# Tap order, lead of the turned samples, six tents, and a two-row table in a two-layer deformable convolution

## The edit

The sampling of layer 0 goes through the taps column by column (ky fastest) in place of row by row; the rows of positions, the row weights and the filters are picked by `tap_of`. There are six tent buffers in place of four. ACT copies a tap's turned samples two units later than before (after the second unit of the next tap in place of the fourth of the present one), and PE weighs them one unit later. The table of layer 1 has two rows per entry, the pixel and the one below; a gather of 2 KB reads two entries that lie side by side, and its index counts elements in place of entries. `norm1` writes the table in four stores per image in place of eight.

```diff
-TENTS = 4
+TENTS = 6
+def tap_of(m):
+    return m % 3 * 3 + m // 3
...
-            return (0, WIN) if slow else REACH[s // GP // 3 - 1]
+            return (0, WIN) if slow else REACH[s // GP % 3 - 1]
...
-                                row = d["px_pos"][ds(st, 1), DG * k:DG * (k + 1)].rearrange("a (g h) n -> h a g n", h=2)[h]
+                                row = d["px_pos"][ds(st, 1), DG * tap_of(k):DG * (tap_of(k) + 1)].rearrange("a (g h) n -> h a g n", h=2)[h]
...
-                        nc.tensor.matmul(ps_o[:], w_dcn[:, k % K], samp_t[:, k % 2], start=(k % K == 0),
+                        nc.tensor.matmul(ps_o[:], w_dcn[:, tap_of(k % K)], samp_t[:, k % 2], start=(k % K == 0),
...
-                        ky = s // GP // 3 - 1
+                        ky = s // GP % 3 - 1
...
                         if l % GP == 0:
                             turn_over(l // GP - 2)
-                        if l % GP == 1:
+                        if l % GP == 2:
                             weigh(l // GP - 3)
...
-                        if l % GP == GP - 1:
-                            copy_turned(l // GP - 2)
-                        if not slow and s == 16 and not (opens and item == 0):
+                        if l % GP == 1:
+                            copy_turned(l // GP - 3)
+                        if not slow and s == 20 and not (opens and item == 0):
                             store(items * i + item - 1, n if item else n - 1, (item - 1) % STRIPS)
...
-                        wts = by_row(row_w[:, j], slow)[:, COMBOS * s:COMBOS * (s + 1)]
+                        own = tap_of(s // GP) * GP + s % GP
+                        wts = by_row(row_w[:, j], slow)[:, COMBOS * own:COMBOS * (own + 1)]
...
-                        if not slow and l % STEPS == 9 and not (opens and l < STEPS):
+                        if not slow and l % STEPS == 11 and not (opens and l < STEPS):
                             add_arm(items * i + l // STEPS - 1)
...
+    d["columns"] = nc.dram_tensor("columns", (B * TW * TW + 2, 2, C), F32, kind="Internal").ap()
...
                     for y in range(2):
-                        for x in range(2):
-                            for r in range(2):
-                                rows = table[r + 1 - y:r + 1 - y + H].rearrange("(t q) x k c -> q x t k c", q=2)
-                                pool.dma_start(rows[0, 1 - x:1 - x + W, :, 2 * y + x], turned[r * W:(r + 1) * W, j]).then_inc(table_st, 16)
+                        for r in range(2):
+                            rows = table[r + 1 - y:r + 1 - y + H].rearrange("(t q) x k c -> q x t k c", q=2)
+                            pool.dma_start(rows[0, 1:1 + W, :, y], turned[r * W:(r + 1) * W, j]).then_inc(table_st, 16)
...
-            table = d["table"].rearrange("b y x k c -> (b y x) (k c)")
+            table = d["columns"].rearrange("(n x) k c -> n (x k c)", x=2)
...
-                                            bass.IndirectOffsetOnAxis(index[:, j, q:q + 1], 0)).then_inc(got_ld[g], 16)
+                                            bass.IndirectOffsetOnAxis(index[:, j, q:q + 1], 1)).then_inc(got_ld[g], 16)
...
-                lk.link(nc.vector.tensor_scalar(index[:, j], flat[:], base[:, ds(st, 1)], None, ALU.add))
+                lk.link(nc.vector.tensor_scalar(index[:, j], flat[:], base[:, ds(st, 1)], float(2 * C), ALU.add, ALU.mult))
...
-                        ins = nc.vector.tensor_tensor(wts[:, j, 2 * y + x], a[:, 0], b[:, 1], ALU.mult)
+                        ins = nc.vector.tensor_tensor(wts[:, j, 2 * x + y], a[:, 0], b[:, 1], ALU.mult)
```

More of the change, by code:

```diff
@@ L670 @@
 ADDS = {NEAR: (True, False, True)}
+def tap_of(m):
+    return m % 3 * 3 + m // 3
 def adds_before(l):
-    return sum(ADDS[REACH[m % STEPS // GP // 3 - 1][1]].count(True) for m in range(l) if pool_sums(m % STEPS, False))
+    return sum(ADDS[REACH[m // GP % 3 - 1][1]].count(True) for m in range(l) if pool_sums(m % STEPS, False))
 def units_before(l, slow, on_pool):
@@ L1086, in turn @@
                             heights(items * i + item + 1, (item + 1) % 2, items // 2 * i + (item + 1) // 2 + 1, s)
-                        if l % GP == GP - 1:
-                            copy_turned(l // GP - 2)
-                        if not slow and s == 16 and not (opens and item == 0):
+                        if l % GP == 1:
+                            copy_turned(l // GP - 3)
+                        if not slow and s == 20 and not (opens and item == 0):
                             store(items * i + item - 1, n if item else n - 1, (item - 1) % STRIPS)
                     if slow:
+                        copy_turned(taps - 3)
                         copy_turned(taps - 2)
@@ L1111, in body @@
                     copy_turned = tap_steps(B, False)
+                    copy_turned(-3)
                     copy_turned(-2)
@@ L1244, in sem, with columns_of @@
             return keep[-1]
+        def columns_of(n):
+            own = d["columns"][ds(n * TW * TW, TW * TW)]
+            return own.rearrange("(y x) k c -> y x k c", x=TW)
         g_avg, ident = sb("n_gavg", [C, C]), sb("n_ident", [C, C])
         w1, b1 = sb("n_w1", [C, K, C]), sb("n_b1", [C, 1])
-        zeros = sb("n_zeros", [TW, 4 * C])
+        zeros = sb("n_zeros", [TW, 2 * C])
         x1 = sb("n_x1", [C, 2, HW])
@@ L1453, in _ @@
             with pool.Fori(0, B) as n:
-                table = d["table"][ds(n, 1)].rearrange("a y x k c -> (a y) x (k c)")
+                table = columns_of(n).rearrange("y x k c -> y x (k c)")
                 for e in (0, TW - 2, TW - 1):
                     pool.dma_start(table[e], zeros[:]).then_inc(zero_st, 16)
+                for e in (0, TW - 1):
                     pool.dma_start(table[1:TW - 2, e], zeros[0:TW - 3]).then_inc(zero_st, 16)
@@ L1462, in _ @@
                     pool.dma_start(y_rows[64:128, r], zeros[0:64, 0:W]).then_inc(zero_st, 16)
-            pool.wait_ge(zero_st, 16 * 10 * B)
+            pool.dma_start(d["columns"][B * TW * TW:].rearrange("e k c -> e (k c)"), zeros[0:2]).then_inc(zero_st, 16)
+            pool.wait_ge(zero_st, 16 * (9 * B + 1))
             with pool.Fori(0, B // 2) as i:
@@ L1474, in _ @@
                     pool.dma_start(y_rows[:, W:W + HW], y1[:, j].rearrange("p s n -> p (s n)")).then_inc(y1_st, 16)
-                    table = d["table"][ds(n, 1)].rearrange("a y x k c -> (a y) x k c")
+                    table = columns_of(n)
                     for y in range(2):
-                        for x in range(2):
-                            for r in range(2):
-                                rows = table[r + 1 - y:r + 1 - y + H].rearrange("(t q) x k c -> q x t k c", q=2)
-                                pool.dma_start(rows[0, 1 - x:1 - x + W, :, 2 * y + x], turned[r * W:(r + 1) * W, j]).then_inc(table_st, 16)
+                        for r in range(2):
+                            rows = table[r + 1 - y:r + 1 - y + H].rearrange("(t q) x k c -> q x t k c", q=2)
+                            pool.dma_start(rows[0, 1:1 + W, :, y], turned[r * W:(r + 1) * W, j]).then_inc(table_st, 16)
                     pool.wait_ge(h1_st, 16 * n + 16)
@@ L1484, in _ @@
                     pool.sem_inc(y1_stored, 1)
-                    pool.wait_ge(table_st, 128 * n + 128)
+                    pool.wait_ge(table_st, 64 * n + 64)
                     pool.sem_inc(turned_free, 1)
```

## The computation

```python
# layer 0 (in 8 groups of channels; also masked)
py = hh + ky + off_y;  px = ww + kx + off_x          # ky = k // 3 - 1, kx = k % 3 - 1
val = (v00 * w00 + v01 * w01 + v10 * w10 + v11 * w11) * mask
x = x + relu(einsum('bgckhw,ogck->bohw', val, wr) + b) + feat_arm
# layer 1, on h = groupnorm(x)
sampled = v00*(1-ly)*(1-lx) + v01*(1-ly)*lx + v10*ly*(1-lx) + v11*ly*lx
d_out = einsum('bckhw,ock->bohw', sampled, w) + b
out = batchnorm(conv3x3(relu(batchnorm(conv3x3(h, w1, b1))), w2, b2))
x = x + relu(d_out + out)
```

## The kernel as it stood

| | |
|---|---|
| median of 3 runs | 8662.09 us (8614.59 to 8669.53) |
| the profiled execution | 8664.62 us |
| its span | 8662.8 us |
| PE busy | 6836.2 us (79%) |
| DVE busy | 6552.6 us (76%) |
| POOL busy | 5298.3 us (61%) |
| ACT busy | 4915.5 us (57%) |
| DMA | 1687.67 MB, mean 195 GB/s |

### Profiler output for the unedited kernel

One profiled execution on the slowest core, in us unless ns is written; L12 is line 12 of the kernel. 1 busy time (PEld: TensorE's weight loads), 2 busy tenths in 40 slices (PEclk: granted clock), 3 DMA queues, 4 the chain that ended last, 5 costly groups with the idle time before them and its releaser, 6 DMA issues. The chain is left out here.

```text
span 8662.8 us, 204240 instructions
## 1 busy us (share of the span) xinstructions
PE 6836.2 (79%) x64497; PEld 4399.5 (51%) x64497; DVE 6552.6 (76%) x14322; ACT 4915.5 (57%) x9503; POOL 5298.3 (61%) x6423
## 2 busy tenths in 40 slices
PE   6799889888888888888889776577777777777770
PEld 2488667666666666666666665222222222222220
DVE  7677788888888888888888644577777777777773
ACT  3222188888888888888888411344444444444441
POOL 1100177777777777776777511577777777777770
PEclk8899989999999999999999888788888888888885
DMA  5322287787778787777778688677777777777778
GB/s 220 132 70 71 73 190 179 184 188 174 185 178 189 177 188 177 186 186 175 182 178 183 184 227 220 199 229 232 228 229 231 228 229 231 227 230 231 229 223 320
DMA packets 659711, 1687.67 MB, mean 195 GB/s; under 512 B 77880, under 2 KB 85816, under 8 KB 648512
## 3 DMA queue, kind: packets, MB, share of 16 engines
q1 hardware_dynamic: 404719, 819.38, 38.0%
q0 software_dynamic: 226384, 806.38, 31.7%
q10 hardware_dynamic: 27648, 50.34, 1.6%
HBM read 1425.35 MB, written 250.46 MB: 193 GB/s over the span
## 5 line engine op out<-in xcount | busy, mean ns | idle before, releaser
L1736 POOL DMA_INDIRECT f_got<-table,f_index x2312 | 2276.2, 985 | 745.0 <-issue 731.3
L1813 DVE SCALAR_TENSOR_TENSOR f_samp<-f_got,f_wts,f_samp 128x128 f32<-128x128 f32 x6912 | 1976.4, 348 | 622.9 <-ACT f_samp L1670 460.8
L935 POOL TENSOR_TENSOR s_prodp<-s_prodp 128x384 f32<-128x384 f32 (+1 forms) x2048 | 1494.6, 730 | 834.6 <-DVE s_prodp L1181 621.1
L1012 PEld LDWEIGHTS s_ps_s<-s_fx,s_tent 64*128 64x128 f32 x24576 | 1517.0, 196 | 484.8 <-ACT s_tent L1076 264.7
L1012 PE MATMUL s_ps_s<-s_fx,s_tent 64*128 64x96 f32 x24576 | 1663.6, 286 | 88.0 <-ACT s_tent L1076 52.3
L1071 ACT ACTIVATE s_dist<-s_px,s_jcol 128x512 f32<-128x512 f32 x2304 | 1630.7, 708 | 39.0 <-issue 34.0
L1076 ACT ACTIVATE s_tent<-s_dist 128x512 f32<-128x512 f32 x2304 | 1430.0, 621 | 261.4 <-PE s_ps_s L1017 189.3
L1670 ACT ACTIVATE f_samp<-f_got,f_wts 128x128 f32<-128x128 f32 x2312 | 738.3, 390 | 1208.4 <-DMA f_got<-table,f_index 1173.4
L1181 DVE TENSOR_TENSOR s_prod<-s_ps_s,s_roww 128x768 f32<-128x768 f32 x1280 | 1199.2, 949 | 226.7 <-PE s_ps_s L1012 142.8
L1181 DVE TENSOR_TENSOR s_prodp<-s_ps_s,s_roww 128x768 f32<-128x768 f32 x1024 | 972.2, 949 | 318.1 <-PE s_ps_s L1017 151.1
L1194 DVE TENSOR_REDUCE s_samp<-s_prod 128x128 f32<-128x768 f32 x1280 | 1205.0, 942 | 0.0
(11 more groups left out here) (210 smaller groups left out, 7593.5 us busy)
## 6 DMA issues: line engine op xcount, KB each, us to landing
s_px<-px_pos SPq DMA_DIRECT2D x1152, 512.0 KB, 6.5
table<-n_turned POOLq DMA_DIRECT2D x64, 1024.0 KB, 27.8
f_got<-table,f_index POOLq DMA_INDIRECT x2312, 3.8
o_win<-off SPq DMA_DIRECT2D x66, 330.0 KB, 3.0
f_win<-h SPq DMA_DIRECT2D x65, 330.0 KB, 5.6
s_fx<-fx SPq DMA_DIRECT2D x128, 160.0 KB, 7.4
f_y<-y SPq DMA_DIRECT2D x64, 320.0 KB, 4.3
ym_pos<-o_ym POOLq DMA_DIRECT2D x65, 288.0 KB, 2.4
```

The lines of the kernel that those rows point to most:

```text
L935: nc.gpsimd.tensor_tensor(row(to, wide), row(to, wide), row(by, wide), ALU.add).then_inc(add_s, 1)
L1012: ins = nc.tensor.matmul(at(slice(0, C)), tent[own, l % TENTS, t * 128:(t + 1) * 128], fx[own, j, r0:r0 + count, g:g + CPG], start=True, s ...
L1736: pool.indirect_dma_start(got[:, g, t], None, table, bass.IndirectOffsetOnAxis(index[:, j, q:q + 1], 0)).then_inc(got_ld[g], 16)
L1813: ins = nc.vector.scalar_tensor_tensor(out, src, w, out, ALU.mult, ALU.add)
```

## On the chip

New time over old: 0.9742, so faster.

The change made the kernel faster: 8422.31 us (median of 4 runs, 8395.19 to 8440.82) against 8643.89 us (median of 4 runs of the kernel before, beside them). The ratio is 0.9742, with a 95% interval of 0.9696 to 0.9788.

What follows compares the result with a forecast made beforehand. The prediction took layer 0's sampling as bound by no single engine, with DVE's busy time as the floor. From 8662 us it took 300 (sampling) and 70 (norm phase), giving 8292; it predicted 8290 us, between 8100 and 8480.

Steps and rivals of the forecast that it cites:

- The waits between engines as the bound of the sampling: Layer 0's sampling: no single engine binds; in 3617 us PE, DVE and ACT now and then wait for another over few buffers.
- VectorE's busy time as its floor: Layer 0's sampling: with the waits gone, DVE's busy time is the floor, 537 us below the window's 3617 us.
- That TensorE's stops under "issue" came from its instructions: Sampling: ky = 0 units draw instructions twice as fast, twelve running; their matmuls stood 258 us under "issue"; new order spreads them.
- The lead of ScalarE by six tents and a later copy: Sampling: ACT runs some five units ahead instead of three, so its extra work at a strip's start need not stop PE.
- 300 us from the sampling: Layer 0's sampling: about half of the 537 us goes, 270 us, which over the whole phase (some 4020 us) is 300 us.
- 70 us from the norm phase: Norm phase: 32 of 64 stores of 1 MB vanish, 150 us at most; PE's 239 of 334 us leaves less, 70 us.
- No change in the gather: Gather: keeps its 2 KB per partition and POOL's 985 ns with 315 ns of issue, so no change.
- The way to a slower kernel: Sampling, if ACT had no lead: 576 turn-overs wait for the later copy, 320 us, about 8910 us; slower by over 1%: 0.06.

## Review

### Why the prediction was right, and where its terms were off

The prediction was right: faster by over 1%, and 8422 us within 8100 to 8480, with 8290 named as the likeliest. The width of the range covers it rather than the sum: of the 370 us that the sum took off, 222 came. The main cause of the outcome is the new order of taps. The sampling works in units, 36 to a strip of the image, each one tap for one pair of channel groups; the twelve whose tap has ky = 0 are made of twice as many matmuls as the others. TensorE, on whose results VectorE waits in the sampling, ran out of instructions while these twelve ran in a row, and the new order spreads them. With the order alone the kernel took 8538.5 us against 8651.3 (113 us less), and TensorE's stops in the middle of a unit, each of which ends 1.1 to 2.0 us after a block of 16 KB of instructions has landed by DMA, fell from 242 to 132 us. The halved table alone gave 87 us (8564.4 us), the six tents with the later copy alone 51 us (8600.2 us).

- **The waits between engines as the bound of the sampling: right; VectorE's busy time as its floor: wrong.** The prediction took the phase as bound by no single engine, and counted down to VectorE's busy time. VectorE's work in the phase did not change; its idle time fell from 569 to 424 us and the phase from 3792 to 3645 us. But the prediction's own window has TensorE busy for 3202 us and VectorE for 3080 us of 3617, so TensorE's work was the higher floor, 415 us below and not 537. It did not change either (3347 and 3340 us in the phase).
- **That TensorE's stops under "issue" came from its instructions: right for the larger part.** Of the 284 us before the matmuls of the ky = 0 units, 217 us fall in the middle of a unit, with an instruction block just landed. With three quarters of one bulk load left out, these fell to 17 us. With these units built from half as many matmuls, TensorE had about 100 us more to do, and the kernel was 75 us faster. The other 67 us stand before a unit's first matmul and are nearly all waits for VectorE to free a PSUM buffer; the new order ends these too.
- **The lead of ScalarE by six tents and a later copy: right in kind.** Alone it cut the weight loads' wait for ScalarE's tents from 238 to 149 us. It cost a wait of 42 us of its own: a strip's first weighing waits for the addition of the strip before, which moved two units back.
- **300 us from the sampling: mis-sized; it was 147.** Half of VectorE's idle time was to vanish, a share that the prediction took from no row; a quarter did. Of TensorE's 431 us of idle time before, 242 were stops for instructions, and 114 of these stayed, since blocks still came late, also in the other units. Its other idle time hardly moved (189 to 177 us): the lead alone took it to 128 us, but beside the new order, with which it was 185 us, the lead gained little. The phase was also taken as some 4020 us, where it is 3792 from first to last compute; that is 17 of the 300 us.
- **70 us from the norm phase: a little too small; alone it was 87 us.** The step took TensorE's 239 us of work in 334 us as a floor that leaves little, from a window that covers only a part of the phase (394 us of work in 580). And part of that time was itself made by the stores: GpSimd stood 327 us at their issue and gave other buffers back late, TensorE waited 51 us for that, and its mean granted clock in the phase was 0.82. With half the stores these waits are gone and the clock is 0.89.
- **No change in the gather: right.** 985 ns before, 983 after, with the index in elements; the phase took 3006 and 3004 us.
- **The way to a slower kernel, in which TensorE's turning of the samples waits for ScalarE's later copy: it did not happen.** With the lead alone TensorE's idle time before these matmuls fell, from 44 to 13 us.

### What to carry to other kernels

When several engines wait for each other through short buffers, a wait that goes is worth its length only up to the next wait: with three quarters of one bulk load left out, 223 us of TensorE's stops for instructions went, its other idle time grew by 130 us, mostly waits for GpSimd, and the phase was 110 us shorter. A wait under "issue" need not be one for instructions: see whether it falls in the middle of a run of matmuls that need nothing new, or whether it ends each time just after another engine's instruction. Look at idle time under "issue" in an unrolled stream beside the bytes of the instruction queue and the DMA share; where units with many instructions stand together, spread them among the others before making any of them faster. And an engine that only issues stores can hold up the compute, if it also frees buffers: halving its stores let it give the buffers back earlier, and freed more than the shares of busy time let one expect.

### What the runs showed of the hardware

- TensorE's instructions come by DMA in blocks of 16 KB, 256 matmuls and weight loads each (453 blocks; 357 with 24,576 records fewer). The sampling's long loop, some 13,000 records a pass, fetches them again on every pass: 105,216 records, and 444 blocks landed in the phase. The short loops of the other phases do not: 23,778 records and 9 blocks.
- Such a block is moved in 1.24 us (mean), but at a DMA share of 0.78 TensorE stopped 105 times in the middle of a unit until a block had landed, 2.3 us on average and 242 us in 3.8 ms; at a share of 0.21 it was 19 us. The Trainium skill, on the page "Runtime: NRT & Kernel Launch" under "Instruction fetch mechanics", also has blocks of 16 KiB with 256 instructions, as the trace does, and says that the cost of crossing from one block to the next is mostly hidden. In this kernel 105 of the sampling's 444 blocks end such a stop, and these cost 242 us; the measurement decides.
- A gather whose index counts elements and which reads 2 KB from any multiple of 1 KB costs GpSimd and the transfer the same as one by whole entries: 983 against 985 ns, 3.8 us to landing in both.
- 64 stores of 1 MB on one queue, issued in bursts of eight, held the issuing engine for 327 us in all; 32 of them, in bursts of four, for 2 us.
